# Token layers of a language-model tower: the last pair's normalisings on another engine, pair 1's projections and loads at another place

### Which function is being tuned?

```python
x = embed[src] + _pos_encoding(s, D)
for i in range(N):                                  # N = 4 layers, H = 8 heads of DK = 16
    q = (x @ Wq[i] + bq[i]).reshape(b, s, H, DK).transpose(0, 2, 1, 3)
    k = (x @ Wk[i] + bk[i]).reshape(b, s, H, DK).transpose(0, 2, 1, 3)
    v = (x @ Wv[i] + bv[i]).reshape(b, s, H, DK).transpose(0, 2, 1, 3)
    scores = jnp.einsum('bhqd,bhkd->bhqk', q, k) * scale
    attn = jax.nn.softmax(scores, axis=-1)
    o = jnp.einsum('bhqk,bhkd->bhqd', attn, v)
    o = o.transpose(0, 2, 1, 3).reshape(b, s, D) @ Wo[i] + bo[i]
    x = _layernorm(x + o, g1[i], be1[i])
    f = jax.nn.relu(x @ W1[i] + b1[i]) @ W2[i] + b2[i]
    x = _layernorm(x + f, g2[i], be2[i])
return _layernorm(x, gf, bf)

def _layernorm(x, g, b):
    m = jnp.mean(x, axis=-1, keepdims=True)
    v = jnp.mean((x - m) ** 2, axis=-1, keepdims=True)
    return (x - m) / jnp.sqrt(v + EPS) * g + b
```

### Which lines change?

The lists of steps are edited after they are sorted. Pair 1's projections (Aq, Ak, V) go ahead of pair 0's first maxima scores on TensorE, and what reads them ahead of pair 0's first maximum on VectorE. On GpSimd the last part of pair 1's split goes ahead of the gather for pair 2. On the sync engine the key loads of pair 1 go ahead of pair 0's transfer x0, and the projection weights of layers 1 to 3 are loaded behind pair 1's key loads and not behind pair 0's. For pair-step 15 alone, the six steps X1, N1a, N1b, X2, N2a, N2b move from GpSimd to VectorE, right behind C1d and C4d.

```diff
+MOVES = {
+    "pe": ((("Aq", 1), ("M0.0", 0)), (("Ak", 1), ("M0.0", 0)), (("V", 1), ("M0.0", 0))),
+    "vector": ((("rq", 1), ("m0.0", 0)), (("rk", 1), ("m0.0", 0)), (("Vc", 1), ("m0.0", 0))),
+    "gpsimd": ((("zq", 1), ("GA", 2)), (("zk", 1), ("GA", 2))),
+    "sync": ((("lk", 1), ("x0", 0)),),
+}
+LAST_NORMS = {"C1d": ("X1", "N1a", "N1b"), "C4d": ("X2", "N2a", "N2b")}
 def places_of(engine):
...
+    for item, ahead_of in MOVES.get(engine, ()):
+        steps.remove(item)
+        steps.insert(steps.index(ahead_of), item)
+    for first, norm in LAST_NORMS.items():
+        for step in reversed(norm):
+            if engine == "gpsimd":
+                steps.remove((step, LAYER_PAIRS - 1))
+            elif engine == "vector":
+                steps.insert(steps.index((first, LAYER_PAIRS - 1)) + 1, (step, LAYER_PAIRS - 1))
+    return steps
...
-                if (step, g) == ("lk", 0):
+                if (step, g) == ("lk", 1):
                     sp.dma_start(*w.projections(t, 1, LAYERS - 1)).then_inc(sem["w_proj"], 16)
...
+            elif step in ("X1", "X2"):
+                norm = "C1" if step == "X1" else "C4"
+                k = slot[norm]
+                dve.wait_ge(sem["rstd_ready"], root_at[(norm, g)] + 1)
...
+                for i in range(4):
+                    ins = dve.tensor_scalar(m.xhat[:, k, i, :], m.rbuf[:, k, i, :], m.mv[:, k, i, 0:1],
+                                            m.rstd[:, k, i:i + 1], ALU.subtract, ALU.mult)
+                ins.then_inc(sem["xhat_ready"], 1)
+            elif step in ("N1a", "N2a"):
...
+                chain.step(dve.tensor_tensor(m.R[:, 4 * p:4 * p + 4, :], m.xhat[:, slot[norm]], bc4(w.row(l, 3 if norm == "C1" else 5)), ALU.mult))
+            elif step in ("N1b", "N2b"):
+                R = m.R[:, 4 * p:4 * p + 4, :]
+                dve.tensor_tensor(R, R, bc4(be1b2[:, l % 2, :] if step == "N1b" else w.row(l, 6)), ALU.add
+                                  ).then_inc(sem["res_x1" if step == "N1b" else "res_x"], 1)
```

More of the change, by code:

```diff
@@ L1895, in places_of @@
     last = LAYER_PAIRS - PAIRS
-    return [(step, g) for _, step, g in sorted(rows) if (g < last or step not in ("C5", "C5c")) and (g < PAIRS or step not in START_STEPS)
-            and (g >= 2 or step != "GA")]
+    steps = [(step, g) for _, step, g in sorted(rows) if (g < last or step not in ("C5", "C5c")) and (g < PAIRS or step not in START_STEPS)
+             and (g >= 2 or step != "GA")]
+    for item, ahead_of in MOVES.get(engine, ()):
[8 more added lines that the diff above has]
+    return steps
 def token_layers(nc, block, m, t, sem, banks, stack):
@@ L1917, in token_layers @@
     norms = [x for x in order["vector"] if x[0] in ("C1d", "C4d")]
-    applied = [x for x in order["gpsimd"] if x[0] in ("X1", "X2")]
+    applied = [x for engine in ("gpsimd", "vector") for x in order[engine] if x[0] in ("X1", "X2")]
     rooted = [x for x in order["gpsimd"] if x[0] in ("C1p", "C4p")]
@@ L2272, in _ @@
                 dve.wait_ge(sem["stats_ready"], n + 1)
+            elif step in ("X1", "X2"):
+                norm = "C1" if step == "X1" else "C4"
+                k = slot[norm]
+                dve.wait_ge(sem["rstd_ready"], root_at[(norm, g)] + 1)
+                lin_ready(dve, "C2" if norm == "C1" else "C5", g - 1)
+                dve.wait_ge(sem["res_x1"] if norm == "C1" else sem["res_x"], g)
+                dve.wait_ge(sem["xhat_ready"], apply_at[(norm, g)])
+                for i in range(4):
[3 more added lines that the diff above has]
+            elif step in ("N1a", "N2a"):
+                norm = "C1" if step == "N1a" else "C4"
+                dve.wait_ge(sem["xhat_ready"], apply_at[(norm, g)] + 1)
+                chain.step(dve.tensor_tensor(m.R[:, 4 * p:4 * p + 4, :], m.xhat[:, slot[norm]], bc4(w.row(l, 3 if norm == "C1" else 5)), ALU.mult))
[3 more added lines that the diff above has]
+                                  ).then_inc(sem["res_x1" if step == "N1b" else "res_x"], 1)
     @block.gpsimd
```

### What does the profiler show before the change?

The page is one execution under the profiler, slowest core; times in us unless marked ns, Lnnn a source line. Parts: engine busy times, 40 slices in busy tenths (PEclk is TensorE's granted clock), DMA queues, the critical chain, the costliest instruction groups (busy, mean ns, idle before and its releaser), DMA issues. The chain is left out here.

```text
span 1103.7 us, 21069 instructions
## 1 busy us (share of the span) xinstructions
PE 974.3 (88%) x7350; PEld 711.0 (64%) x7350; DVE 608.5 (55%) x1802; ACT 592.2 (54%) x1332; POOL 428.5 (39%) x630
## 2 busy tenths in 40 slices
PE   2399999999999998626898999996899999997898
PEld 1256676667666665413776776784688888885564
DVE  4366776666667675136353111125377767784773
ACT  4166676676667665326435444316455555543476
POOL 6426777776667766648103000014400010037200
PEclk9699999999999999866698899998799999996899
DMA  4855444555464440010100111100000010006841
GB/s 126 176 106 133 94 94 100 141 117 111 102 154 95 94 94 12 1 33 0 47 3 10 29 30 29 46 8 1 20 10 11 11 56 14 1 1 148 207 97 37
DMA packets 54416, 71.82 MB, mean 65 GB/s; under 512 B 9476, under 2 KB 46624, under 8 KB 50464
## 3 DMA queue, kind: packets, MB, share of 16 engines
q1 hardware_dynamic: 53160, 67.33, 26.2%
q0 software_dynamic: 1152, 3.15, 1.1%
HBM read 48.96 MB, written 17.56 MB: 60 GB/s over the span
## 5 line engine op out<-in xcount | busy, mean ns | idle before, releaser
L2237 DVE TENSOR_REDUCE t_nmax<-banks 128x2 f32<-128x512 f32 x256 | 166.5, 685 | 84.5 <-PE banks L2047 79.3
L2166 ACT ACTIVATE t_probs<-banks 128x512 f32<-128x512 f32 x256 | 144.8, 592 | 79.8 <-PE banks L2069 78.4
L2047 PE MATMUL banks<-t_packed 96*128 96x256 bf16 x512 | 91.2, 278 | 15.3 <-DMA t_packed<-t_qk_pairs 13.3
L2325 POOL TENSOR_SCALAR xhat<-t_rbuf,mv,rstd 128x128 f32<-128x128 f32 x128 | 100.1, 795 | 3.3
L2069 PE MATMUL banks<-t_packed 120*128 120x256 bf16 x512 | 91.5, 276 | 9.3 <-DMA t_packed<-t_mT 8.7
L2047 PEld LDWEIGHTS banks<-t_packed 96*128 96x128 bf16 x512 | 47.5, 99 | 55.0 <-issue 27.0
L863 ACT ACTIVATE hid<-banks,b 128x512 f32<-128x512 f32 x64 | 43.5, 686 | 70.7 <-PE banks L768 70.0
L2069 PEld LDWEIGHTS banks<-t_packed 120*128 120x128 bf16 x512 | 46.3, 98 | 47.5 <-issue 21.0
L1197 ACT ACTIVATE l_probs<-banks,l_shift 128x256 f32<-128x256 f32 x128 | 59.4, 472 | 28.2 <-DVE l_shift L1238 25.5
L906 DVE SCALAR_TENSOR_TENSOR acc<-banks,gates,acc 128x128 f32<-128x128 f32 (+1 forms) x72 | 20.1, 342 | 98.0 <-PE banks L788 98.0
L2082 PE MATMUL banks<-t_probs,t_v 128*32 128x256 f32 x1024 | 72.3, 387 | 0.6 <-ACT t_probs L2166 0.6
(11 more groups left out here) (378 smaller groups left out, 2101.2 us busy)
## 6 DMA issues: line engine op xcount, KB each, us to landing
t_qk_pairs<-t_parts SPq DMA_DIRECT2D x32, 384.0 KB, 2.5
t_packed<-t_qk_pairs SPq DMA_DIRECT2D x32, 384.0 KB, 5.4
t_packed<-t_qk_pairs SPq DMA_DIRECT2D x32, 256.0 KB, 6.0
t_packed<-t_qk_pairs SPq DMA_DIRECT2D x32, 128.0 KB, 6.7
w<-in_L_ffn_w SPq DMA_DIRECT2D x16, 256.0 KB, 2.7
t_packed<-t_mT SPq DMA_DIRECT2D x32, 96.0 KB
g_qk_pairs<-g_parts SPq DMA_DIRECT2D x8, 384.0 KB, 5.3
g_packed<-g_qk_pairs SPq DMA_DIRECT2D x8, 384.0 KB, 4.7
```

What stands on the lines that cost most here:

```text
L2047: ins = pe.matmul(m.mbank[:, n % 3, i * S:(i + 1) * S], m.packed[0:MROW, 0, p, h, c + qt * P:c + (qt + 1) * P], m.packed[0:MROW, 1, p, h, ...
L2166: act.activation(m.probs[:, n % 6, :], m.sbank[:, n % 2, :], ACT.Exp).then_inc(sem["probs_ready"], 1)
L2237: dve.tensor_reduce(m.nmax[:, b, u // 4, 2 * hp:2 * hp + 2], m.mbank[:, n % 3, :].rearrange("p (i k) -> p i k", i=2), AX.X, ALU.max, negat ...
L2325: ins = pool.tensor_scalar(m.xhat[:, k, i, :], m.rbuf[:, k, i, :], m.mv[:, k, i, 0:1], m.rstd[:, k, i:i + 1], ALU.subtract, ALU.mult)
```

### How long did it take before?

| what | value |
|---|---|
| median of three runs | 1107.82 us |
| the profiled execution | 1105.52 us, span 1103.7 us |
| busy: TensorE, VectorE, ScalarE, GpSimd | 974.3, 608.5, 592.2, 428.5 us |
| first maxima scores of pair 0 (M0.0) | start at 36.88 us |
| first loads of pair 1 (lq), then (lk) | issued from 45.91 and from 48.98 us |
| last write of the token layers (GpSimd, N2b of pair 15) | 484.60 us, for 1.26 us |
| first work after the token layers settle (VectorE) | 488.37 us |

### What was predicted before the run?

The prediction took two serial chains, not an engine's total, to bound the kernel where the change acts. Gains of 5.7 us at the end and 2.5 us at the start sum to 8.2 us, giving 1099.6 us, range 1094.5 to 1104.5.

### Faster or slower?

The edit hardly moved the run time (-0.41%).

The change makes the kernel a little faster: 1104.93 us median over 20 runs (1101.26 to 1108.69) against 1109.69 us over 20 runs of before (1103.88 to 1117.08). The ratio is 0.9959 with a 95% interval of 0.9941 to 0.9978, so 2.4 to 6.5 us of 1109.69. The profiled execution of after has a span of 1100.0 us.

A forecast was written before the change was run, and what follows sets the result against it.

The forecast's parts named there:

- Second normalising of pair 15 on VectorE: End of the token layers: normalising, multiply and add on VectorE instead of GpSimd save 2.3 + 1.1 = 3.4 us on the chain.
- First normalising of pair 15 on VectorE: End of the token layers: four tiles on VectorE save 2.3 us on the chain; multiply and add hidden behind the feed-forward.
- The start: Pair 0's maxima: transfer issued about 3 us earlier, scores near 51 us, a gain of 2.5 us.
- the queue: At the start: pair 0's maxima stand behind pair 1's loads and the weights; shared badly, they land about 8 us later, 1110 us.
- a saturated TensorE: After the start: TensorE, saturated from there, carries the start's gain of 2.5 us on.
- The sum, 8.2 us: Whole kernel: 5.7 us from the end of the token layers and 2.5 us from the start.
- within half a per cent: Whole kernel: outcome class for a time within half a per cent of before, chance 0.18, beside faster 0.78 and slower 0.04.

### Why was the prediction wrong?

The main cause of the outcome: of the two normalisings of pair 15 that moved to VectorE only the second got shorter on the chain, by 3.23 us, with 1.35 us behind it; the first met GpSimd's work and gained 0.05 us, and the moves at the start gained nothing in the traces, as pair 0's maxima waited behind more transfers. The forecast was 1099.6 us and the kernel took 1104.93. Of these 5.3 us, 1.9 are the base, 1107.82 us over three runs in the forecast and 1109.69 over twenty; 3.4 are the gain, 4.8 us and not 8.2.

From the start of pair 15's output projection to the first work of the next stage, the parts are, in us. The first column is a second profile of the kernel before, which like that of the change has a stretch of about 7 us near 441 us in which TensorE's granted clock is halved; the last is the full change with GpSimd kept from its multiply and add for pair 14 until VectorE has done the first normalising:

| stretch | before, profiled again | full change | GpSimd held back as well |
|---|---|---|---|
| output projection to TensorE's start on the first normalising | 7.94 | 7.87 | 5.91 |
| from there to the second sum | 12.98 | 13.12 | 12.39 |
| statistics and root | 3.56 | 3.55 | 3.54 |
| second normalising, multiply, add | 5.80 | 2.57 | 2.57 |
| last write to the next stage's first work | 2.51 | 1.16 | 1.15 |
| sum | 32.79 | 28.27 | 25.56 |

The change saves 4.5 us here: 3.23 in the second normalising and 1.35 in the settling behind it. The measured gain of the whole kernel is 4.8 us by the medians. In the first profile of before the sum was 32.25 us, 0.5 less, all of it between the first normalising and the second sum (12.44 us). That stretch follows TensorE's granted clock, whose mean over it was 0.76 in that profile and with GpSimd held back (12.39 us), 0.72 in the second profile of before (12.98) and 0.71 in the full change (13.12).

Point by point:

- Second normalising of pair 15 on VectorE, forecast 3.4 us: right, it gave 3.23. VectorE's four tiles took 1.11 us, not the estimated 0.8, and GpSimd's had taken 3.13; the multiply and the add took 0.69 each as forecast.
- The settling before the next stage, not in the forecast: the next stage's first VectorE work came 2.51 us after GpSimd's last write and 1.16 us after VectorE's. It came as a gift of 1.35 us. Why is not known; GpSimd's own end may also be later than its record.
- First normalising of pair 15 on VectorE, forecast 2.3 us: this step failed. It gave 0.05 us, 3.13 to 3.08. The forecast took VectorE's time from a row in which GpSimd did not slow it, an add of 128 x 512 from 493.75 to 494.44 us. The change itself made the collision: with three steps of pair 15 gone from GpSimd's list, the next there, the multiply and add for pair 14, started at 464.14 us, just ahead of VectorE's first tile, where they had stood behind pair 15's until then. VectorE's first two tiles ended 0.08 and 0.09 us after a GpSimd instruction. With GpSimd held back until the four tiles were done they took 1.11 us, and the kernel took 1101.36 us median, ratio to before 0.9903; the full change had 1104.93 and 0.9959. The Trainium skill, in "SBUF — State Buffer", section "Who interferes with whom", says that VectorE in its two-port modes and GpSimd exclude each other for whole instructions, and that the one that issues first wins. The trace agrees for the first tile, which began 0.12 us behind GpSimd's multiply. The second tile's record begins 0.07 us ahead of GpSimd's add (465.41 against 465.48), while the first tile was still running, and it too ended behind GpSimd's instruction; so who wins is not shown there by the order of the records. In which mode VectorE ran, no run shows. The trace of before held a sign of the collision, one row behind the one that the forecast read: GpSimd's small add began while VectorE's ran, ended 0.06 us after it and took 0.47 us, where the same line took 0.20 at 491.11.

```profile
494.03 0.47 POOL L581 TENSOR_TENSOR f_nb<-f_nb,f_rs 128x4 f32<-128x4 f32 x1
```

- The start, where pair 1's projections and loads were pulled ahead of pair 0's maxima, forecast 2.5 us: this step failed too. Its first half was right: VectorE took the maxima without a break and the transfer was issued 3.9 us earlier (forecast 3). The second half, that the scores would start near 51 us, was not: they started at 53.16 instead of 53.86, and pair 1's first maxima scores not earlier at all. The prediction named the queue and undersized it: a transfer issued 3 us earlier and scores near 51 leave it some 6 us, as before (5.92), and it took 9.15. Ahead of the transfer stood pair 1's loads, 2 x (384 + 256 + 128) KB, and 768 KB of weights, and the DMA engines were 97 to 101% busy from its issue until 52 us. Before, the weights had been issued at 28.27 us and the key loads behind the transfer; now the weights were issued at 41.73 and landed at 52.9, just ahead of the scores. The 0.7 us that the scores did gain were gone by pair 1's first maxima scores; TensorE's granted clock was 0.50 from 56 to 58 us and 0.76 before, which fits but was not tested by itself. With pair 1's key loads and the weights issued behind the transfer again, it needed at most 3.9 us from issue to scores, not 9.15, the scores started at 48.38, pair 1's first maxima scores 3.6 us earlier than in the full change, and the median fell to 1096.86 us; some 4.6 us of that fall are not explained by the token layers. The Trainium skill, in "DMA: Bandwidth & Descriptors", section "Queues, rings and completion order", says that each DMA engine takes a queue's descriptors in ring order; the 9.15 us behind the key loads and the weights and the 3.9 us ahead of them agree.
- The forecast that a saturated TensorE carries a gain of the start to the end: supported, by one profile of each kernel. With pair 0's maxima issued ahead of pair 1's key loads and the weights, 3.6 us at pair 1's first maxima scores were still 3.5 us at the next stage, 400 us later.
- The sum, 8.2 us: 2.3 and 2.5 of it did not come, 1.35 came unforeseen, by luck. The time came out 0.4 us above the range, and the gain, 0.41%, on the side of "within half a per cent", which had a chance of 0.18.

What stays open: the moves at the start, run alone, took 1109.48 us, 2.2 us under before, ratio 0.9977 (0.9953 to 1.0002). Their trace shows no gain, and the normalisings run alone, at 1105.02 us, had the median of the full change; but the interval shuts out neither a gain of 2.5 us nor none.

### What carries over to other kernels?

When work moves from one engine to another, look at what moves up on the engine that was relieved: if the two hold each other up, as VectorE and GpSimd did here, its next instruction can land exactly on the moved one. A wait that keeps it off for a microsecond can be worth more than the idle time it costs: here TensorE's wait fell by 1.97 us. When transfers are pulled forward in a shared queue, a small transfer that ends the wait must stay ahead of the large ones: here the issue came 3.9 us earlier and the wait behind the bytes queued ahead grew by 3.2 us. One profile per kernel is not enough for a difference of a few microseconds where the clock of TensorE falls in some executions and not in others.

### What did the runs show of the hardware?

- A VectorE normalise of 128 x 128 f32 took 0.34 us alone and 1.22 and 1.42 us beside a GpSimd multiply or add of 128 x 512 f32. VectorE's add of 128 x 512 f32 went from 0.69 to 1.64 us beside GpSimd's multiply, and that multiply from 1.26 to 1.70.
- TensorE's clock was halved for about 7 us near 441 us in the later profile of before and not in the first, which ran the same code; pair 15's output projection started 2.65 us later (458.77 against 456.12), where the output projection before it had started 0.16 us later (433.47 against 433.31).
- The same barrier let VectorE go on 2.51 us after a last write by GpSimd, in three profiles, and 1.15 to 1.16 us after one by VectorE, in four.
- A transfer of 96 KB took 9.15 us from its issue to the scores that waited for it with 768 KB of key loads and 768 KB of weights issued ahead of it, and at most 3.9 us with these issued behind it.
